# A two-layer decoder on one core: the cross attention's batch end one turn later, router logits and residual sums on other engines

### Which function is being tuned?

```python
def _L1_xattn_ref(x, context, Wq, Wk, Wv):
    q = x @ Wq.T
    k_raw, v_raw = context @ Wk.T, context @ Wv.T
    ...
    q = _rmsnorm(q)
    k = _rmsnorm(k)
    attn = softmax(einsum('bhnd,bhmd->bhnm', q, k) * 8 ** -0.5)
    return einsum('bhnm,bhmd->bhnd', attn, v)...

def _L1_ffn_ref(x, Wr, br, W1, b1, W2, b2):
    logits = (x @ Wr + br)[..., 0]
    weights, idx = jax.lax.top_k(logits, 16)
    ...
    out_l = gelu(fx @ W1 + b1, approximate=False) @ W2 + b2
    xw = softmax(weights)[..., None] * out_l
    return x.at[bidx, tokens].add(xw)

x = _layernorm(x + _L0_attn_ref(...))
x = _layernorm(x + _L0_xattn_ref(...))
x = _layernorm(x + _L0_ffn_ref(...))
x = _layernorm(x + _L1_attn_ref(...))
x = _layernorm(x + _L1_xattn_ref(x, ctx_2048, ...))
x = _layernorm(x + _L1_ffn_ref(x, ...))
```

### Which lines change?

In the cross attention VectorE divides the heads of a batch one turn later than before, in the middle of the normalisation of a newer batch; Pool adds the residual for the first six batches, and VectorE takes the statistics after that. The mean squares of the coming batch are taken one turn ahead, before the copies of kT. For those six batches Pool multiplies the normalised row by the router's weights, and ScalarE adds the products up (an activation with an accumulator) and adds the bias. TensorE transposes the second half of a batch's head outputs behind the transposes of queries and keys. The doubled rows of x are made by ScalarE, in two instructions. The last turns order VectorE's work anew: the ranks of the first four batches come before the last diagonals.

```diff
--- before.py
+++ after.py
@@ -275,7 +275,7 @@
         F["ol"] = w[:, 3328:3584]
         w = WK[3][:, 1, 1280:2048]
         F["row"] = WK[3][:, 0, 1280:1280 + EARLY * P].rearrange("p (t b) -> p b t", b=EARLY)
-        F["junk"] = w[:, 512:768]
+        F["junk"] = w[:, 256:768].rearrange("p (b n) -> p b n", b=2)
         logit_dram = nc.dram_tensor("logit_dram", (P, EARLY), F32)
         for i, n in enumerate(("logit", "max", "above", "tied", "rank", "keep", "e", "esum", "w", "ve", "rstd", "slot", "far", "raw")):
             F[n] = w[:, 8 * i:8 * i + 8]
@@ -451,6 +451,10 @@
 
             return PS[:, 6 + k, :] if (j, p) == (0, 0) else bank(p, k)
 
+        def crossed(p):
+
+            return WK[3][:, p, H2 * PAD:H2 * PAD + C]
+
         def VP(p):
 
             return WK[3][:, p, 0:H2 * PAD].rearrange("p (h d) -> p h d", d=PAD)
@@ -721,11 +725,22 @@
 
             pads(1)
 
-            def turn(new, old):
-                if old:
-                    norm_tail(*old, 4)
-
-            staggered(pool, turn)
+            def routed(b):
+                if b == 0:
+                    pool.wait_ge(w5_in, 96)
+                elif b > 1:
+                    pool.wait_ge(S["F_logit"], b - 1)
+                pool.drain()
+                pool.tensor_tensor(F["junk"][:, b % 2, :], X[:, b, :], wr, ALU.mult).then_inc(S["A_by"], 1)
+
+            for b in range(B):
+                j, p = divmod(b, 2)
+                if b < B - 2:
+                    pool.wait_ge(S["A_div"], B + b + 1)
+                    pool.tensor_tensor(R[:, p, :], X[:, b, :], crossed(p), ALU.add).then_inc(S["A_x_bias"], 1)
+                norm_tail(j, p, 4)
+                if b < B - 2:
+                    routed(b)
 
             for lo, hi in ENDS:
                 pool.wait_ge(S["F_stats"], hi)
@@ -1148,14 +1163,18 @@
                 dve.scalar_tensor_tensor(y, t, 5.0, y, ALU.add, ALU.mult)
                 dve.drain()
 
-            def normalise_qk(j, p):
+            def mean_squares(j, p):
 
                 dve.wait_ge(S["E_sq"], nth(j, p))
                 dve.tensor_reduce(msq[:, p, :], WK[2][:, p, 0:512].rearrange("p (h d) -> p h d", d=D2), AX.X, ALU.add)
                 dve.drain()
                 dve.tensor_scalar(msq[:, p, :], msq[:, p, :], RMS_EPS, None, ALU.add)
+
+            def inverse_roots(j, p):
                 dve.drain()
                 inv_sqrt(msq[:, p, :], rms[:, p, :], rec[:, p, :])
+
+            def normalise_qk(j, p):
                 x = WK[2][:, p, 0:512].rearrange("p (n h d) -> p n h d", n=2, d=D2)
                 rest = WK[2][:, p, 512:1024].rearrange("p (n h d) -> p n h d", n=2, d=D2)
                 qk = parts(p)
@@ -1252,32 +1271,37 @@
                 if b == -1:
                     add_shared(B - 1)
                 if b == B - 1:
+                    mean_squares(0, 0)
+                    inverse_roots(0, 0)
                     normalise_qk(0, 0)
                 if b >= 0:
                     residual(b)
 
 
-            def residual(j, p):
+            def heads_divided(j, p):
                 dve.wait_ge(S["E_o"], nth(j, p))
                 o = PS[:, 4 * p + 2:4 * p + 4, :].rearrange("p k (h d) -> p (k h) d", d=PAD)
                 dve.reciprocal(rec[:, p, 0:H2], o[:, :, D2])
                 dve.drain()
-                att = WK[3][:, p, H2 * PAD:H2 * PAD + C]
-                dve.tensor_tensor(att.rearrange("p (h d) -> p h d", d=D2), o[:, :, 0:D2],
-                                  rec[:, p, 0:H2].unsqueeze(2).broadcast_to([P, H2, D2]), ALU.mult)
-                dve.drain()
-                r_free(j, p, 4)
-                dve.tensor_tensor(R[:, p, :], X[:, j * 2 + p, :], att, ALU.add)
+                dve.tensor_tensor(crossed(p).rearrange("p (h d) -> p h d", d=D2), o[:, :, 0:D2],
+                                  rec[:, p, 0:H2].unsqueeze(2).broadcast_to([P, H2, D2]), ALU.mult).then_inc(S["A_div"], 1)
+
+            def row_stats(j, p):
+                if j == PAIRS - 1:
+                    dve.drain()
+                    r_free(j, p, 4)
+                    dve.tensor_tensor(R[:, p, :], X[:, j * 2 + p, :], crossed(p), ALU.add)
+                else:
+                    dve.wait_ge(S["A_x_bias"], nth(j, p, before=B))
                 ln_stats(j, p, 4)
 
-            def copy_kT(j, p):
-                for i in range(2):
-                    dve.wait_ge(S["E_kT"], nth(j, p, 2, i + 1))
-                    dve.tensor_copy(ET(p, 2 + i), bank(p, 2 + i).bitcast(BF16)).then_inc(S["E_kT_sb"], 1)
+            def copy_kT(j, p, i):
+                dve.wait_ge(S["E_kT"], nth(j, p, 2, i + 1))
+                dve.tensor_copy(ET(p, 2 + i), bank(p, 2 + i).bitcast(BF16)).then_inc(S["E_kT_sb"], 1)
 
             def logit(b):
                 dve.wait_ge(normed, 2 + 4 * B + b + 1)
-                dve.tensor_tensor_reduce(F["junk"], X[:, b, :], wr, 1.0, 0.0, ALU.mult, ALU.add, F["raw"][:, b:b + 1])
+                dve.tensor_tensor_reduce(F["tmp"][:, 0:2, :].rearrange("p b n -> p (b n)"), X[:, b, :], wr, 1.0, 0.0, ALU.mult, ALU.add, F["raw"][:, b:b + 1])
                 dve.drain()
                 dve.tensor_scalar(F["logit"][:, b:b + 1], F["raw"][:, b:b + 1], br, None, ALU.add).then_inc(S["F_logit"], 1)
 
@@ -1287,8 +1311,10 @@
                     last = dve.tensor_scalar(F["diag"][:, b, :], ident, F["logit"][:, b:b + 1], None, ALU.mult)
                 last.then_inc(S["F_diag"], 1)
 
+            def highest(lo, hi, row):
+                dve.tensor_reduce(F["max"][:, lo:hi], row, AX.X, ALU.max)
+
             def ranks(lo, hi, row):
-                dve.tensor_reduce(F["max"][:, lo:hi], row, AX.X, ALU.max)
                 for b in range(lo, hi):
                     dve.tensor_scalar(F["tmp"][:, b, :], row[:, b - lo, :], F["logit"][:, b:b + 1], 0.0, ALU.is_gt, ALU.add,
                                       accum_out=F["above"][:, b:b + 1])
@@ -1314,35 +1340,45 @@
                 dve.tensor_scalar(F["keep"][:, at], F["rank"][:, at], float(TOPK), None, ALU.is_lt)
                 dve.tensor_tensor(F["e"][:, at], F["logit"][:, at], F["max"][:, at], ALU.subtract).then_inc(S["F_rank"], 1)
 
-            def turn(new, old):
+            def turn(new, old, coming):
+                older = divmod(2 * old[0] + old[1] - 1, 2) if old and old != (0, 0) else None
+                if new and new != (0, 0):
+                    inverse_roots(*new)
+                if older and new:
+                    heads_divided(*older)
                 if new and new != (0, 0):
                     normalise_qk(*new)
-                if new is None:
-                    for b in range(EARLY, B - 1):
-                        logit(b)
-                    diagonals(range(EARLY, B - 1))
+                if older and new:
+                    row_stats(*older)
+                if coming:
+                    mean_squares(*coming)
+                if new:
+                    copy_kT(*new, 0)
+                    copy_kT(*new, 1)
+                    if new == (PAIRS - 1, 1):
+                        heads_divided(*old)
+                        row_stats(*old)
+                else:
                     dve.wait_ge(S["F_got"], 16)
+                    highest(0, EARLY, F["row"])
                     ranks(0, EARLY, F["row"])
                     picks(0, EARLY)
-                if old:
-                    residual(*old)
-                if new:
-                    copy_kT(*new)
-                    b = 2 * new[0] + new[1] - 2
-                    if b == 0:
-                        dve.wait_ge(w5_in, 96)
-                    if 0 <= b < EARLY:
-                        logit(b)
-
-            staggered(dve, turn)
+                    logit(B - 2)
+                    dve.wait_ge(S["F_logit"], B - 1)
+                    diagonals(range(EARLY, B - 1))
+                    heads_divided(*old)
+                    row_stats(*old)
+
+            staggered_ahead(turn)
 
             dve.wait_ge(S["F_row"], 1)
+            highest(EARLY, B - 1, PS[:, 0, 0:(B - 1 - EARLY) * P].rearrange("p (b t) -> p b t", t=P))
             ranks(EARLY, B - 1, PS[:, 0, 0:(B - 1 - EARLY) * P].rearrange("p (b t) -> p b t", t=P))
             picks(EARLY, B - 1)
             logit(B - 1)
             diagonals((B - 1,))
-            dve.tensor_scalar(F["R"], X[:, :, :], 2.0, None, ALU.mult)
             dve.wait_ge(S["F_row"], 2)
+            highest(B - 1, B, PS[:, 1, 0:P].unsqueeze(1))
             ranks(B - 1, B, PS[:, 1, 0:P].unsqueeze(1))
             picks(B - 1, B)
             dve.wait_ge(S["F_gath"], 1)
@@ -1622,9 +1658,20 @@
                 act.wait_ge(S["E_oT"], nth(j, p, 2, i + 1))
                 copy(OT(p)[:, i * 512:(i + 1) * 512], bank(p, i)).then_inc(S["E_oT_sb"], 1)
 
+            def logit(b):
+                if b == 0:
+                    act.wait_ge(w5_in, 96)
+                act.wait_ge(S["A_by"], B + b + 1)
```

(32 more changed lines are left out.)

### Where does the old version spend its time?

One profiled execution on the slowest core, in us unless ns is written; L12 is line 12 of the kernel. 1 busy time (PEld: TensorE's weight loads), 2 busy tenths in 40 slices (PEclk: granted clock), 3 DMA queues, 4 the chain that ended last, 5 costly groups with the idle time before them and its releaser, 6 DMA issues.

```text
span 648.7 us, 11401 instructions
## 1 busy us (share of the span) xinstructions
PE 566.1 (87%) x4037; PEld 458.1 (71%) x4043; DVE 453.3 (70%) x980; ACT 252.1 (39%) x738; POOL 314.1 (48%) x387
## 2 busy tenths in 40 slices
PE   2899978874989899998789999999999899988782
PEld 1777767764988565655788898898898577766582
DVE  6999999999774722222776776776664478888946
ACT  3423333323233333332052542543443467676420
POOL 0335556677432177774467767766765121121201
PEclk9999999997889999998889999999999999999868
DMA  7300000243004134402100002400000000000001
GB/s 252 82 17 18 17 17 17 77 188 130 17 18 145 59 105 158 149 34 81 33 18 16 2 17 60 169 1 2 0 2 1 9 10 19 10 10 18 2 1 66
DMA packets 15320, 33.16 MB, mean 51 GB/s; under 512 B 2624, under 2 KB 11744, under 8 KB 14368
## 3 DMA queue, kind: packets, MB, share of 16 engines
q1 hardware_dynamic: 12912, 26.26, 12.3%
q0 software_dynamic: 2208, 6.03, 3.0%
q10 hardware_dynamic: 144, 0.14, 0.1%
HBM read 27.29 MB, written 5.14 MB: 50 GB/s over the span
## 4 chain that ended last, share of the span: by engine, by line
PE 42%; DVE 18%; issue 15%; POOL 10%; POOLq 8%; DVEq 4%; ACT 2%; DMA 1%; ACTq 0%
PE PS L2051 9%; PE PS L2009 6%; PE PS L1919 4%; PE PS L2025 4%; POOL WK L307 3%; POOLq L586 2%; PE PS L1769 2%; POOL shift L573 2%; POOLq L591 2%; PE PS L1940 2%; PE PS L2035 2%; PE PS L2044 1%; POOL back_dram L644 1%; PE PS L1938 1%; PE PS L2040 1%
## 5 line engine op out<-in xcount | busy, mean ns | idle before, releaser
L1383 ACT ACTIVATE WK<-PS 128x256 f32<-128x256 f32 (+4 forms) x158 | 64.9, 450 | 74.9 <-PE PS L2035 14.1
L1578 ACT ACTIVATE WK<-PS,nmx 128x64 f32<-128x64 f32 (+1 forms) x128 | 41.6, 350 | 65.2 <-DVE nmx L1219 65.2
L2009 PEld LDWEIGHTS PS<-XT,big 128*128 128x128 f32 x512 | 60.3, 193 | 8.7 <-DVE WK L1211 6.0
L2009 PE MATMUL PS<-XT,big 128*128 128x128 f32 x512 | 64.6, 280 | 1.6 <-DVE WK L1184 1.2
L2051 PE MATMUL PS<-big,WK 128*128 128x256 f32 x256 | 56.7, 379 | 0.7 <-ACT WK L1383 0.7
L2051 PEld LDWEIGHTS PS<-big,WK 128*128 128x128 f32 x256 | 48.0, 190 | 7.7 <-ACT WK L1383 1.5
L546 POOL TENSOR_TENSOR ve<-mv,const 128x1 f32<-128x1 f32 x16 | 3.1, 192 | 103.1 <-DVE mv L745 103.1
L691 POOL TENSOR_TENSOR WK<-WK 128x512 f32<-128x512 f32 x32 | 41.8, 1305 | 17.4 <-DVE WK L1211 17.4
L307 POOL TENSOR_TENSOR WK<-down 128x320 f32<-128x320 f32 x32 | 22.0, 722 | 56.4 <-DVE WK L813 56.4
L1211 DVE TENSOR_TENSOR WK<-PS,const 64x512 f32<-64x512 f32 x64 | 44.1, 689 | 0.9
L1726 PE MATMUL PS<-WK,const 128*128 128x256 f32 x192 | 42.6, 380 | 0.3 <-DVE WK L858 0.2
(11 more groups left out here) (316 smaller groups left out, 1391.4 us busy)
## 6 DMA issues: line engine op xcount, KB each, us to landing
gu_w<-in_gu_w SPq DMA_DIRECT2D x1, 3528.0 KB, 11.3
WK<-taps_dram SPq DMA_DIRECT2D x16, 128.0 KB, 2.9
WK<-in_expert_down_w SPq DMA_DIRECT2D x1, 2048.0 KB, 7.9
big<-in_wq SPq DMA_DIRECT2D x1, 2048.0 KB, 7.6
big<-in_wo SPq DMA_DIRECT2D x1, 2048.0 KB, 8.7
signs<-back_dram SPq DMA_DIRECT2D x8, 256.0 KB, 2.8
down<-in_ctxE SPq DMA_DIRECT2D x1, 1536.0 KB, 10.6
x_dram<-X SPq DMA_DIRECT2D x8, 128.0 KB, 1.7
```

The costliest lines, as they stand in the source:

```text
L1383: return act.activation(dst, src, ACT.Copy)
L1578: last = act.activation(weights(i)[:, n * w:(n + 1) * w], PS[:, k, n * w:(n + 1) * w], ACT.Exp, bias=nmx[:, b % 2, h:h + 1], scale=D1 ** - ...
L2009: last = pe.matmul(item_ps(2 + i)[:, n * T:(n + 1) * T], wq[:, k, c:c + D1], XT[:, b % 2, k, :], start=(k == 0), stop=(k == KC - 1))
```

### How long did it take before?

| what | value |
| --- | --- |
| time, median of 3 runs | 651.05 us (650.55 to 651.96) |
| the profiled execution | 650.55 us, span 648.7 us |
| PE busy over the span | 566.1 us (87%) |
| DVE busy | 453.3 us (70%) |
| ACT busy | 252.1 us (39%) |
| POOL busy | 314.1 us (48%) |
| chain that ended last, by engine | PE 42%, DVE 18%, issue 15%, POOL 10%, POOLq 8%, DVEq 4%, ACT 2% |

### What happened to the run time?

About level: a run takes 0.44% less time than it did.

| | before | after |
| --- | --- | --- |
| time, median of 5 runs | 650.55 us (649.73 to 651.96) | 647.36 us (646.70 to 649.32) |
| ratio | | 0.9956, 95% interval 0.9934 to 0.9977 |
| the profiled execution, and its span | 650.55 us, 648.7 us | 649.32 us, 647.4 us |

The kernel became 0.44% faster, about 2.9 us (the ratio compares the means; the medians lie 3.2 us apart). The profiled execution of after is the slowest of its five, that of before lies at its median, so the two traces differ by 1.3 us only; what follows compares stretches of the traces, and names the timed ratio beside them.

The account below looks back on a forecast made before the run. VectorE bounds the cross attention, then a loop of 10.5 to 10.7 us. About 4.5 us to the last scores, minus 2.1, plus 1.3 and the doubling: about 4.5, with earlier key copies 4.8; 646.3 us, range 643.2 to 649.3.

Parts of the forecast that it names:

- VectorE set the pace before: Cross attention: VectorE sets the pace, waiting for nothing in a turn of 11.37 us.
- forecast relief of 1.06 us a turn: Cross attention, six turns: VectorE loses the residual add (0.42 us) and the logit (0.64 us), 6.4 us in all.
- The next limit: Cross attention: the loop of scores, exponentials, head outputs, queries, transposes and copies binds next, at 10.5 to 10.7 us.
- About 4.5 us to the last scores: Cross attention turns up to the last scores: about 4.5 us gained, with less from first turns and the one without logit.
- the full 0.7 to 0.9 us: Cross attention: gain of one turn once the next loop binds, 0.7 to 0.9 us.
- the 0.5 us that the forecast added: Cross attention, key copies that come earlier: a little more gain, taking the sum from about 4.5 to 4.8 us.
- The tail: Behind the last scores: batch end minus 2.1 us, against two logits gone (1.3 us) and the doubling (0.6 us back).
- one more batch end: Behind the last scores: one more batch end falls on VectorE, minus 2.1 us.
- 1.3 for two logits: Behind the last scores: two logits gone from VectorE, 1.3 us gained.
- The doubling's term: At the end: VectorE loses the row doubling, 1.22 us, of which 0.6 us returns as wait for the last logits.
- The way to a slower kernel: Six turns: ScalarE's logit and mean squares hold up scores, 1.5 us net each, ending at 656 us; slower chance 0.05.

### Why was the prediction right on the whole, and which terms were too large?

The forecast was 646.3 us, in a range of 643.2 to 649.3; the kernel took 647.36 us, 0.44% faster (0.23% to 0.66%). It gained 2.9 us where 4.8 was forecast.

**The main cause.** The kernel became faster because a turn of the cross attention became shorter: in the traces seven turns (from one start of the transposes of queries and keys to the next) took 75.09 us instead of 78.16, 3.07 us less. Both halves of the change are needed for it. With the first six logits back on VectorE the turns that hold one took 10.9 to 11.3 us instead of 10.6 to 10.9, and the kernel 1.0008 (0.9999 to 1.0017) of before: the gain was gone. With TensorE's old order put back (both halves of the head outputs transposed before the next queries) the turns took 11.0 to 11.2 us, all but the last, and the kernel 1.0003 (0.9991 to 1.0015): gone as well within the noise, though its trace keeps 0.33 us of the 1.31 us that the changed kernel's trace gains from the first transposes to the end. Before the change a turn with a logit took up to 11.66 us, and in the one of 11.37 us VectorE worked without a wait. TensorE for its part stood 0.65 us in a turn until ScalarE had copied the transposed queries. The new order fills that wait with half of the output transposes, and with TensorE's old order put back it was there again, 0.71 us.

**That VectorE set the pace before** was right for the turns with a logit: it worked without a wait through one of 11.37 us, and giving it the logits back took the gain away. One price was missing. Pool's product for the logit lengthens one of VectorE's instructions by 0.27 us, so that of the forecast relief of 1.06 us a turn 0.79 were left.

**The next limit, forecast at 10.5 to 10.7 us a turn,** was met: 10.64 to 10.73 us in five of the seven turns, with TensorE busy 10.14 us of 10.65. The forecast named the loop of scores, exponentials, head outputs, queries, transposes and copies as that limit; VectorE's own chain is as long (in one turn of 10.65 us it did not wait at all, in another turn it waited 0.27 us), and the runs do not say which of the two binds. The Trainium skill says in "Perfetto Trace Analysis", section "Optimization Strategies", that where the matmul engine idles for others, those blocking it should be sped up; the loss with the logits back on VectorE (1.0008 of before) agrees. The run with TensorE's old order shows that relieving the blocker is not enough alone: VectorE was relieved and then waited 0.66 us for the squares.

**"About 4.5 us to the last scores" was too large.** The trace has 2.03 us (from the first transposes to the last scores it took 81.07 us before and 79.04 after). Two things were mis-sized. The forecast counted six turns with a logit to give up. Before the change only four had one (the turns of 11.17, 11.37, 11.66 and 11.38 us); the next two logits stood behind the last turn, where the forecast counted them a second time. The first two turns, without a logit, took 10.87 us and gave only 0.21 us each, the one of 11.17 gave 0.30, and the full 0.7 to 0.9 us came in three turns only. And the last turn, for which the forecast had no loss, lost 1.04 us from its transposes to its scores. There TensorE has no coming batch to work on and waits for VectorE, 2.37 us now instead of 1.30; behind that stretch the granted clock fell from 1.00 to 0.50, and 32 transposes took 3.17 us instead of 1.95. With 36 small products in the gap the clock stayed at 1.00, the scores came 1.61 us earlier, and the kernel took 0.9946 (0.9933 to 0.9960) of before, against 0.9968 (0.9958 to 0.9978) of a kernel that differs from the changed one only in the place of the doubling. The Trainium skill states in "TensorE: Matmul & The Clock Gate", section "What's actually happening", that a gate sets this engine's clock by how busy it has recently been; the trace and the run with the small products agree. With the small products those scores came 2.33 us behind the start of the transposes, where it had been 2.91 before the change. So the 0.5 us that the forecast added, without a row, for key copies that come earlier is about what the last turn gives at full clock; in the changed kernel the fall of the clock hid it.

**The tail** was forecast as minus 2.1 us for one more batch end, plus 1.3 for two logits, plus 0.6 for the doubled rows: minus 0.2. The stretch from the last scores to the last row's maximum got 0.51 us longer. The batch end cost 2.04 us and the logits gave about 1.4 (three took 2.2 us before, one takes 0.8 now), both as forecast. The doubling's term failed: it was worth about 0.05 us, not 0.6, as VectorE then waits 1.01 us for TensorE's product in its place. With the doubling back on VectorE the kernel took 0.9968 (0.9958 to 0.9978) of before, not to be told from the change's 0.9956 (0.9934 to 0.9977).

**The way to a slower kernel**, that ScalarE's logit would hold up the scores, did not come: the logit ended before the squares could begin, which still waited 1.05 us for TensorE.

**What was luck.** The forecast gain of 4.8 us was 1.7 times the measured one. By the traces the miss is larger: from the first transposes to the end they have 127.27 us before and 125.96 after, 1.31 us less. The time lies well inside the range by a timed gain of 2.9 us that the traces account for only in part.

**What stays open.** The traces differ by 1.3 us, the timed runs by about 2.9. The profiled execution of after was 2.0 us above its median; in which part of the kernel the other executions are faster, a single trace doesn't show. The work ahead of the cross attention is the same in all six kernels and took 519.3 to 521.4 us in their traces, so that executions differ by as much as 2.1 us before the change begins to act. With the doubling put back on VectorE the kernel was 0.32% faster than before (about 2.1 us, on another chip), and its trace has 1.45 us from the first transposes on. Not built was a kernel in which VectorE is relieved but keeps its own old order of work, so what that order contributes is not known.

### What carries over to other kernels?

Work taken from the engine that sets the pace is worth only the distance to the next loop, so that loop is to be walked through instruction by instruction and shortened in the same change; here, with either half taken back, nothing measurable was left. Count the turns one by one, since the first ones and the last lack parts of a steady turn, and count moved work once. Where the pipeline drains, an earlier finish of other work can widen TensorE's idle stretch and cost the clock; and work in front of a wait that stays costs nothing, so moving it away gives nothing.

### What did the runs show of the hardware?

- Behind an idle stretch of TensorE of 2.37 us (2.17 and 2.42 in two more traces) in the last turn the granted clock fell from 1.00 to 0.50, while it stayed full there behind one of 1.30 us in the kernel before and one of 1.10 us with TensorE's old order put back. The length of a single wait does not decide it: in the kernel before the clock fell a little later, behind waits of 1.30, 0.97 and 0.26 us with work between them. 36 products of about 0.06 us, read by nobody, kept it up through the last scores, which came 1.61 us earlier in the trace.
- Pool's product of two operands in SBUF (0.64 to 0.68 us) lengthened one of VectorE's short instructions in five of the six turns that have it: an instruction of 128x64 took 0.50 or 0.51 us, and once 0.71, where it takes 0.23. With the logits back on VectorE, and Pool's product gone, none of these instructions was lengthened. So the relief of 0.64 us for a logit was 0.37 net. The Trainium skill states in "SBUF — State Buffer", section "Who interferes with whom", that a VectorE instruction with two SBUF inputs and a Pool instruction that reads SBUF contend for a shared port, and that the order of issue decides which of them waits; the trace agrees: in one turn Pool's product ran from 545.85 to 546.52, and the stretched instruction, begun at 546.10, ended at 546.60, and in each of the five turns it ended 0.08 or 0.09 us behind Pool's.
